# Counting columns by two digits ahead of an on-chip edge sort, with the degrees counted inside the sort's sweep

## What was changed

The column totals no longer come from the degrees. VectorE splits each edge's column number into two digits (25 and 16 values) and makes their one-hots for 28 tiles at a time, TensorE multiplies them into a histogram of 25 x 16 counts per side, and the counts go out to HBM and back in another layout. The sweep of ranks follows at once. In it, one tile behind the ranks, TensorE counts the degrees from the same column one-hots and from partition one-hots that ScalarE makes alone (GpSimd makes no distances any more); VectorE makes no second set of column one-hots, and it sends rows to GpSimd in groups of 16. The layernorm beside the sweep is spread over the tiles of a group: squares and the normalising relu are done by ScalarE, eight calls of 64 columns each, and the result stays in the accumulator. The tables of steps are made after the second group, the small products of weights behind the sweep. Behind the sweep the degrees give their inverse roots, VectorE scales the accumulator in 14 wide pieces, each is stored to t_g0, and the first pass starts from a buffer of zeros, so that the accumulator isn't cleared.

```diff
+GT = ETILES // CHUNKS
+OHS = 4
+CH, CL, HIST = 25, 16, 28
 EPS = 1e-5
 
...
+                if not (isinstance(n, int) and n + 2 >= CHUNKS):
+                    e.dma_start(X0[h], chunk_of(per_partition(x_in), n + 2)).then_inc(x_in_loaded[h], 16)
...
+            for k in range(WIDES):
+                e.wait_ge(wide_made, k + 1)
+                e.dma_start(per_partition(t_g0)[:, k * WE:(k + 1) * WE], acc[:, k * WE:(k + 1) * WE]).then_inc(wide_stored, 16)
...
+            step(v.tensor_copy(ti, r_m))
+            v.tensor_scalar(ed_i, ti, CL - 1, None, ALU.bitwise_and)
+            step(v.tensor_scalar(ti, ti, 4, None, ALU.logical_shift_right))
+            v.tensor_copy(digits[0].rearrange("p s t -> p (s t)"), ti)
+            step(v.tensor_copy(digits[1].rearrange("p s t -> p (s t)"), ed_i))
+            e.wait_ge(const_in, 16 * 4)
+            for k in range(ETILES // HIST):
+                h = k % 2
+                wait_past(e, hist_mm, HIST * (k - 1))
+                for ohs, n, digit in ((hist_hi[h], CH, digits[0]), (hist_lo[h], CL, digits[1])):
+                    v.tensor_tensor(ohs.rearrange("p (t s n) -> p t s n", s=2, n=n),
+                                    iota16[:, 0:n].unsqueeze(1).unsqueeze(1).to_broadcast([P, HIST, 2, n]),
+                                    digit[:, :, k * HIST:(k + 1) * HIST].rearrange("p s t -> p t s").unsqueeze(3).to_broadcast(
+                                        [P, HIST, 2, n]), ALU.is_equal).then_inc(hist_oh, 1)
+            v.scalar_tensor_tensor(t1, r_m, float(P), q_p, ALU.mult, ALU.add).then_inc(ends_known, 1)
+            v.tensor_tensor(upper16[:, :], ones16, lower16, ALU.subtract)
+            e.wait_ge(hist_mm, ETILES)
+            v.tensor_copy(hist_sb[0:2 * CH, :], PS[0:2 * CH, 3584:3584 + 2 * CL]).then_inc(dve_prep, 1)
...
-            def degree_tile(t, h):
-                for s in range(2):
-                    wait_past(e, deg_mm, 2 * (t - 2) + s + 1)
-                    v.tensor_scalar(oh_m[h][s], iota16[:, 0:COLS], r_m[:, ds(t + s * ETILES, 1)], None,
-                                    ALU.is_equal).then_inc(deg_oh, 1)
...
+            e.wait_ge(counts_in, 32)
+            v.tensor_reduce(total[:, 0:2], both(col_n), AX.X, ALU.add).then_inc(dve_prep, 1)
...
+            def step_tables():
...
+            def column_onehots(t, u):
+                for s in range(2):
+                    v.tensor_scalar(oh_c[s][u % OHS], iota16[:, 0:COLS], r_m[:, ds(t + s * ETILES, 1)], None,
+                                    ALU.is_equal).then_inc(rk_oh, 1)
...
+                for u in range(GT):
+                    t = g * GT + u
+                    if not (last and u == GT - 1):
+                        column_onehots(t + 1, u + 1)
+                    for s in range(2):
+                        e.wait_ge(rk_low, 2 * t + s + 1)
+                        v.tensor_tensor_reduce(PS[:, 2048 + 512 * s:2048 + 512 * s + COLS], PS[:, 512 * s:512 * s + COLS],
+                                               oh_c[s][u % OHS], 1.0, 0.0, ALU.mult, ALU.add,
+                                               posf[:, s * GT + u:s * GT + u + 1]).then_inc(rk_pick, 1)
+                    if u in (1, 4, 5, 7):
+                        first_vector(e, g, c, m, u, link)
...
+                wait_past(e, sent[c], 16 * 2 * GT * m)
+                v.scalar_tensor_tensor(row_i[c], pos_lo, float(ETILES), pos_hi, ALU.mult,
+                                       ALU.add).then_inc(rk_row, 1)
...
+            column_onehots(0, 0)
+            links = group(0, 0, 0)
+            group(0, 1, links)
+            step_tables()
+            with e.Fori(1, CHUNKS // 2) as m:
+                for c in range(2):
+                    group(m, c, (2 * m + c) * links)
+            group(CHUNKS // 2, 0, (CHUNKS - 1) * links)
...
+                step(v.tensor_copy(deg[:, s * COLS:(s + 1) * COLS], PS[:, 1024 + s * 512:1024 + s * 512 + COLS]))
+            step(v.tensor_tensor(deg_sum, deg[:, 0:COLS], deg[:, COLS:], ALU.add))
+            v.tensor_scalar(maxdeg[:, :], deg_sum, 1.0, None, ALU.max).then_inc(dve_prep, 1)
...
+            step(v.reciprocal(dinv[:, :], rdeg[:, :]))
+            step(v.tensor_scalar(deg_sum, deg_sum, 1.0, None, ALU.is_ge))
+            step(v.tensor_tensor(dinv[:, :], dinv[:, :], deg_sum, ALU.mult))
+            for k in range(WIDES):
+                wide = acc[:, k * WE:(k + 1) * WE].rearrange("p (c d) -> p c d", d=D)
+                v.tensor_tensor(wide, wide, dinv[:, k * WIDE:(k + 1) * WIDE].unsqueeze(2).to_broadcast([P, WIDE, D]),
+                                ALU.mult).then_inc(wide_made, 1)
...
+            mean, var, rstd, root = stat[0]
+            x, here = X0[h], chunk_of(acc, n)
+            if u == 1:
+                e.wait_ge(x_in_loaded[h], 16 * (j + 1))
+                v.tensor_reduce(mean, c3(x), AX.X, ALU.add).then_inc(centered, 1)
+            elif u == 4:
+                e.wait_ge(squared, n + 1)
+                v.tensor_reduce(var, c3(SQ0), AX.X, ALU.add).then_inc(var_ready, 1)
+            elif u == 5:
+                e.wait_ge(root_ready, n + 1)
+                link(v.reciprocal(rstd, root))
+                v.scalar_tensor_tensor(var, mean, -1.0 / D, rstd, ALU.mult, ALU.mult).then_inc(rstd_there, 1)
+            elif u == 7:
+                e.wait_ge(normalised, n + 1)
+                wait_past(e, first_stored[h], 16 * j)
+                v.scalar_tensor_tensor(R0[h], here, 1.0 / 3.0, x, ALU.mult, ALU.add).then_inc(v1_done, 1)
...
-                wait_past(e, deg_row, k - 1)
-                e.activation(sq[w], diff[w], ACT.Square).then_inc(deg_sq, 1)
-
-            def onehot_rows(k, w):
-                e.wait_ge(deg_sq, k + 1)
-                wait_past(e, deg_mm, 4 * (k - 1))
-                e.activation(oh_p[w], sq[w], ACT.Relu, scale=-1.0, bias=ones32).then_inc(deg_row, 1)
...
+            def row_square(t, u):
+                wait_past(e, deg_row, t - 1)
+                for s in range(2):
+                    ins = e.activation(sq_p[u % 2][:, s * P:(s + 1) * P], iota16[:, 0:P], ACT.Square, scale=-1.0,
+                                       bias=q_p[:, ds(t + s * ETILES, 1)])
+                ins.then_inc(deg_sq, 1)
+
+            def row_onehot(t, u):
+                e.wait_ge(deg_sq, t + 1)
+                wait_past(e, deg_mm, t - 1)
+                e.activation(oh_p[u % 2], sq_p[u % 2], ACT.Relu, scale=-1.0, bias=ones32).then_inc(deg_row, 1)
+
+            def first_scalar(n, h, u):
+
+                mean, var, rstd, root = stat[0]
+                if u == 2:
+                    e.wait_ge(centered, n + 1)
+                    for k in range(CC):
+                        at = slice(k * D, (k + 1) * D)
+                        ins = e.activation(SQ0[:, at], X0[h][:, at], ACT.Square, scale=-float(D), bias=mean[:, k:k + 1])
+                    ins.then_inc(squared, 1)
+                elif u == 4:
+                    e.wait_ge(var_ready, n + 1)
+                    e.activation(root, var, ACT.Sqrt, scale=1.0 / D ** 3, bias=eps0_sb).then_inc(root_ready, 1)
+                elif u == 6:
+                    e.wait_ge(rstd_there, n + 1)
+                    for k in range(CC):
+                        ins = e.activation(chunk_of(acc, n)[:, k * D:(k + 1) * D] if isinstance(n, int) else
+                                           acc[:, ds(n * CE + k * D, D)], X0[h][:, k * D:(k + 1) * D], ACT.Relu,
+                                           scale=rstd[:, k:k + 1], bias=var[:, k:k + 1])
+                    ins.then_inc(normalised, 1)
+
+            def group(m, c):
+                g = 2 * m + c
+                for u in range(GT):
+                    t = g * GT + u
+                    if not isinstance(t, int) or t + 1 < ETILES:
+                        row_square(t + 1, u + 1)
+                    row_onehot(t, u)
+                    first_scalar(g, c, u)
+                wait_past(e, sent[c], 16 * 2 * GT * m)
+                for s in range(2):
+                    n = GT * pay_n[s]
+                    e.copy(pring[s][c], pays[s][:, ds(g * n, n)]).then_inc(rk_pay, 1)
...
+            e.wait_ge(dve_prep, 6)
+            e.activation(rdeg[:, :], maxdeg[:, :], ACT.Sqrt).then_inc(act_prep, 1)
...
+            for c in range(2):
+                e.wait_ge(sent[c], 16 * 2 * GT * ((CHUNKS + 1 - c) // 2))
+            e.dma_start(tabs_sb, tab_s.rearrange("(p a) f -> p (a f)", p=P)).then_inc(tab_in, 16)
...
+            for t in range(ETILES):
+                h, u = t // HIST % 2, t % HIST
+                if u == 0:
+                    e.wait_ge(hist_oh, 2 * (t // HIST + 1))
+                mm(PS[0:2 * CH, 3584:3584 + 2 * CL], hist_hi[h][:, u * 2 * CH:(u + 1) * 2 * CH],
+                   hist_lo[h][:, u * 2 * CL:(u + 1) * 2 * CL], start=(t == 0), stop=(t + 1 == ETILES)).then_inc(hist_mm, 1)
...
+            def tile(t, u):
+
+                for s in range(2):
+                    if not (isinstance(t, int) and t == 0):
```

(217 more changed lines are left out.)

338 lines of the change are left out of this document (79 added, 259 removed).

## The program it belongs to

```python
def _layernorm(x, axis=-1, eps=1e-05):
    m = jnp.mean(x, axis=axis, keepdims=True)
    v = jnp.var(x, axis=axis, keepdims=True)
    return (x - m) / jnp.sqrt(v + eps)
...
        ei = jnp.concatenate([adj_t, adj_t[::-1, :]], axis=1)
        row, col = (ei[0], ei[1])
        deg = jax.ops.segment_sum(jnp.ones_like(col, dtype=x.dtype), col, num_segments=n)
        deg_inv_sqrt = jnp.where(deg > 0, jax.lax.rsqrt(deg), 0.0)
        w = deg_inv_sqrt[row] * deg_inv_sqrt[col]
        out_ls = []
        cur = x
        for _ in range(num_layers):
            out_ls.append(cur)
            msg = w[:, None] * cur[row]
            cur = jax.ops.segment_sum(msg, col, num_segments=n)
        return jnp.mean(jnp.stack(out_ls), axis=0)
...
    edge_index = jnp.stack([src, dst])
    h = jnp.maximum(_layernorm(x, axis=-1), 0.0)
    x = x + _L0_gnn_ref(h, edge_index, 3)
```

## Baseline

| | us |
|---|---|
| median of 3 runs | 7743.92 (7742.94 to 7747.1) |
| the profiled execution's own time | 7746.9 |
| its span in the profile | 7745.1 |
| TensorE busy | 5092.9 (66%) |
| GpSimd busy | 4830.5 (62%) |
| VectorE busy | 3761.2 (49%) |
| ScalarE busy | 2098.6 (27%) |

### Its profile

The page is one execution under the profiler, slowest core; times in us unless marked ns, Lnnn a source line. Parts: engine busy times, 40 slices in busy tenths (PEclk is TensorE's granted clock), DMA queues, the critical chain, the costliest instruction groups (busy, mean ns, idle before and its releaser), DMA issues. The chain is left out here.

```text
span 7745.1 us, 121466 instructions
## 1 busy us (share of the span) xinstructions
PE 5092.9 (66%) x24388; PEld 4204.7 (54%) x24389; DVE 3761.2 (49%) x6999; ACT 2098.6 (27%) x5799; POOL 4830.5 (62%) x5002
## 2 busy tenths in 40 slices
PE   5654555477767677777555556976777776677776
PEld 1211111166666666665333335976677665667766
DVE  9988888622222222228566675363223228323422
ACT  6700000011222111225455553152112114222322
POOL 5557777577776777775677773006753770675476
PEclk8767676655555555558777676565557559556655
DMA  0011111111122111114211111131124115112422
GB/s 21 0 31 40 44 40 40 36 27 27 41 53 51 27 27 27 27 27 159 67 38 38 37 38 45 38 111 49 27 80 153 27 27 175 46 27 67 116 52 52
DMA packets 350854, 397.51 MB, mean 51 GB/s; under 512 B 160304, under 2 KB 168240, under 8 KB 350448
## 3 DMA queue, kind: packets, MB, share of 16 engines
q1 hardware_dynamic: 186064, 238.95, 9.6%
q0 software_dynamic: 150528, 131.36, 9.2%
q10 hardware_dynamic: 14112, 25.70, 0.9%
HBM read 211.57 MB, written 182.44 MB: 51 GB/s over the span
## 5 line engine op out<-in xcount | busy, mean ns | idle before, releaser
L775 PE MATMUL PS<-work 128*128 x14112 | 3110.9, 422 | 1214.5 <-DVEq L759 1214.5
L775 PEld LDWEIGHTS PS<-work 128*128 128x128 f32 x14112 | 3039.5, 332 | 1290.0 <-issue 1290.0
L750 DVE TENSOR_TENSOR work<-iota,PS 128x1024 f32<-128x1024 f16 x882 | 1076.8, 1221 | 3239.4 <-issue 1448.9
L727 POOL DMA_INDIRECT work<-t_g,work x1568 | 1480.1, 944 | 553.7 <-issue 477.1
L727 POOL DMA_INDIRECT work<-t_y,work x784 | 740.0, 944 | 911.5 <-DMA work<-idx_d 673.2
L727 POOL DMA_INDIRECT work<-t_s,work x784 | 740.1, 944 | 598.1 <-DMA work<-idx_s 359.8
L942 PE MATMUL PS<-vmix,work 128*128 128x192 bf16 (+1 forms) x2352 | 496.4, 373 | 357.7 <-ACT work L965 352.5
L555 PE MATMUL PS<-work,upper 128*128 128x392 f16 x782 | 348.9, 446 | 494.6 <-DVE work L420 487.7
L555 PEld LDWEIGHTS PS<-work,upper 128*128 128x128 f16 x782 | 79.0, 101 | 871.7 <-DVE work L420 871.7
L1385 PE MATMUL PS<-w_sb,work 128*128 128x128 f32 x3528 | 463.1, 285 | 82.5 <-ACT work L1446 70.9
L942 PEld LDWEIGHTS PS<-vmix,work 128*128 128x128 bf16 x2352 | 279.2, 131 | 434.8 <-ACT work L965 387.1
(11 more groups left out here) (193 smaller groups left out, 4988.3 us busy)
## 6 DMA issues: line engine op xcount, KB each, us to landing
work<-r SPq DMA_DIRECT2D x196, 256.0 KB, 2.9
r<-work SPq DMA_DIRECT2D x147, 256.0 KB, 2.8
work<-t_g,work POOLq DMA_INDIRECT x1568
t_y<-work SPq DMA_DIRECT2D x98, 256.0 KB, 2.1
t_s<-work SPq DMA_DIRECT2D x98, 256.0 KB, 2.3
work<-in_x SPq DMA_DIRECT2D x49, 256.0 KB
t_g<-work SPq DMA_DIRECT2D x49, 256.0 KB, 2.0
t_g<-work ACTq DMA_DIRECT2D x49, 256.0 KB
```

The costliest lines, as they stand in the source:

```text
L727: e.indirect_dma_start(out=rows[:, (k * BT + u) * D:(k * BT + u + 1) * D], out_offset=None, in_=q.table, in_offset=bass.IndirectOffsetOnAx ...
L750: nc.vector.tensor_tensor(onehot[w].rearrange("p (u k) -> p u k", u=GS), iota16[:, 0:P].unsqueeze(1).to_broadcast([P, GS, P]), key_bank(q) ...
L775: ins = nc.tensor.matmul(PS[:, ds(at[GS + u], D)], onehot[w][:, u * P:(u + 1) * P], rows[:, ds(at[u], D)], start=False, stop=True, skip_gr ...
```

## Expected

GpSimd's 784 sends were taken to set the sweep's pace. An earlier start, stalls and a shorter tail, 333 - 15 + 20, were put at about 335 us saved, giving 7405 us, range 7350 to 7510.

## Measured

The edit saved 4.7% of the run time.

| | before | after |
|---|---|---|
| time, us (median of 4 runs) | 7745.51 (7742.94 to 7749.97) | 7383.7 (7380.25 to 7385.45) |
| ratio of the times | | 0.9532, 95% interval 0.9521 to 0.9544 |
| span of the profiled execution, us | 7745.1 | 7383.6 |

The change takes 361.8 us off. The timeline of the changed kernel shows where (start us, us, engine, line, operation). Its first three lines are the digit one-hots, the counts of both digits leaving PSUM and the column counts back from HBM (the line that answers to the first of the earlier trace rows); then come the first column one-hots of the sweep, GpSimd's first and last send, and the first gather of the message pass.

A forecast was written before the change was run, and what follows sets the result against it.

The forecast's parts named there:

- The start: Ahead of GpSimd's first send: without the degree sweep in the chain, first payload near 97 us, 333 us earlier.
- The sweep: Rank sweep: all other engines stay under GpSimd's 20.3 us per group, so its length is kept, plus 15 us.
- Barely: In the sweep: VectorE, TensorE and ScalarE stay only just under GpSimd's 20.3 us per group of 16 sends.
- the stall term: In the sweep: 15 us added for stalls between engines.
- Behind the last send: Clear of 21 us goes, 14 scalings and 12.8 MB of stores come, partly hidden: about as late or 20 us sooner.
- The sum: Whole kernel: 333 - 15 + 20, written as about 335 us saved.
- The strongest rival: In the sweep: three engines wait in turn, 8 us more per group, 390 us, about 7800 us; slower given 0.02.

## Looking back

### Why the prediction was right, and which of its steps missed

The main cause: the degree count no longer stands ahead of the sort's sends. GpSimd's first send starts at 96.25 us instead of 430.56, 334.3 of the 361.8 us. Two runs show that this start is paid one for one. With the histogram made twice the first send came 34.9 us later and the time rose by 34.7 us; with the degree work taken out of the sweep and run ahead of it, the first send came 475.6 us later and the kernel took 7852.13 us, 468 us more than the changed kernel and 112 us more than the kernel before, run beside it. So it is the place of the work that pays, not a cheaper way to count the degrees: ScalarE's share of that was in fact dearer than before, 1.28 us a tile (two squares of 0.391 and a relu of 0.494) where it was 0.68 (0.629 and 0.721 for two tiles).

Point by point:

- The start. Forecast was a first send near 97 us, 333 us sooner; it came at 96.25. The parts were 15.2 us to load and divide (15 forecast), 35.5 us of digit one-hots (40), 3.8 us from the counts in SBUF to the counts back from HBM (8), some 18.6 us of prefix work (13), 4.5 us of ranks (5) and 17.2 us for the first group (16). The errors of single parts, up to 6 us, cancelled; that the sum came within 1 us is in part luck. The forecast also took loading and dividing to be as long as before, and it was not: the first one-hots of the kernel before started at 29.42 us, of the changed kernel at 15.22, 14.2 us sooner. The lines show the division of the edges, then the first one-hots, of the kernel before, and the same division in the changed kernel, which loads the edges first, waits for no more than them, and leaves the copies of the payload to ScalarE:

```profile
13.55 0.57 DVE L259 CAST acc<-acc 128x784 f32<-128x784 int32 x1 [4.71 <-DMA acc<-in_attr]
...
29.42 2.58 DVE L297 TENSOR_SCALAR work<-iota,acc 128x392 bf16<-128x392 f16 x4
```
```profile
3.80 0.57 DVE L324 CAST acc<-acc 128x784 f32<-128x784 int32 x1 [2.64 <-DMA acc<-in_dst]
```

  So of the 334.3 us, 14.2 lie ahead of the one-hots, 312.2 in the histogram that replaces the degree sweep (from the first one-hots to the copy of the column counts out of PSUM, 37.0 us instead of 349.1), and 8.0 between that copy and the first send. No run takes the first and the last of these back alone.
- The sweep. Forecast was that GpSimd's sends keep the pace, "barely", with 15 us added for stalls between the engines. The first half was right; the stall term is the step that missed: the sweep took 1031.4 us from the first to the end of the last send, 1031.8 before, 0.4 us less instead of 15 more. "Barely" was too tight as well: VectorE worked 16.2 us of a group's 20.4 us, ScalarE was busy 660 of 987 us, and VectorE stood 204.6 us in 42 waits for sends to land. Without any degree work the time was 7379.92 us, hardly less; with the norm's two wide steps back on VectorE it was 7387.5 us, hardly more. That these two steps moved to ScalarE is no part of the gain.
- That the sweep kept its length to 0.4 us is luck: two effects of about 10 us cancelled, and the forecast had neither. In the sweep of the kernel before, 85 of the 784 sends took 1.1 to 1.5 us where most take 0.97, together 20.6 us more than at 0.97; in the changed kernel 28 did, 9.8 us more. But 14 sends at its end took 1.63 to 2.36 us under VectorE's wide scalings, 10.0 us more. With the scalings cut to one column in 28 the sends took 1020.7 us. The trace of the kernel before points to what made the 85 sends longer, though no run isolates it: 84 of them start while VectorE is within one of the norm's wide steps with two inputs in SBUF (centring, scaling with relu, residual), and the more of the step is left, the longer the send. With 0.25 us left it took 1.10 us, with 0.44 us 1.28, with 0.57 us 1.42; of the 65 sends that start within the norm's sums, which have one input, none took 1.1 us. One such step and one such send:

```profile
436.94 0.69 DVE L1144 SCALAR_TENSOR_TENSOR work<-work,st 128x512 f32<-128x512 f32 x1
437.19 1.28 POOL L611 DMA_INDIRECT tab_d<-work  x1 [0.30 <-issue]
```

  In the changed kernel 25 of the 28 start within the one wide step of this kind that is left in the sweep, the residual. How many sends are caught hangs on where the steps fall between the sends too: with two of the steps back on VectorE 31 sends were long, 10.5 us more.
- Behind the last send. Forecast was up to 20 us sooner, by the clear of 21 us that goes, with scalings and stores partly under the last sends. It was 25.5 us: the clear took 20.96 us and 5.29 us of gap went with it, which the forecast had not counted, and the scalings, from 1083.85 us on, and their stores were under way while GpSimd still sent, until 1127.60. With the clear put back the time was 7411.67 us, 28.0 us more, and the stretch was 60.2 us long again.
- The sum. 333 - 15 + 20 is 338, not the "about 335" that was written, which changes nothing in the range. The measured gain was some 24 us above that: 15 by the stall term, 5.5 behind the last send, and the rest in single us.
- The strongest rival, three engines one tile apart that hold each other up by 8 us a group, did not come. The rank and degree matmuls took 0.37 to 0.39 us each in their rows, overlapping, and TensorE was busy 582 of 987 us.

That GpSimd's sends are held up by VectorE is what the Trainium skill, "SBUF — State Buffer", section "Who interferes with whom", leads one to look for: a VectorE instruction with two inputs in SBUF contends with a GpSimd instruction that reads SBUF, and the ports that they share are an exclusive lock. The trace agrees for the scalings, whose two inputs are the accumulator and the inverse roots: one send passed for each scaling, 1.63 us and 0.30 us of issue, 1.93 us, beside 27.18 / 14 = 1.94 us for a scaling, and the sends were back at 0.96 us right behind the last one.

### What to carry to other kernels

Ask what the bound stage really needs before it can start, and whether a cheaper way to just that exists: here the sort needed 392 column totals a side, not 50,000 degrees, and a histogram by two digits gave them in about 41 us. Then fill the idle time of the other engines under the bound stage: work that cost 468 us ahead of the sends cost 7 us beside them. Before an engine inside such a stage is relieved, read whether it waits for the bound one; VectorE did here for 205 us, and two steps of each group moved away from it gained 3.8 us. But read also whether the rows of the bound engine grow beside what another engine does: VectorE's wide scalings made 14 sends 10 us longer in all, though nothing waited for VectorE there.

### What the runs showed of the hardware that was not expected

- VectorE's multiplications of 128 x 1792 in f32 with two inputs in SBUF brought GpSimd's indirect sends from 0.97 to 1.63 us, one send for each multiplication; the stores of 896 KB that ran in the same stretch did not: without the wide multiplications most sends beside the stores took 0.97 to 1.03 us. In the kernel before, a send that started within a wide two-input step of 128 x 512 in f32 lasted 1.10 us with 0.25 us of the step left and 1.42 us with 0.57 us left.
- The clear of 128 x 25088 f32 has a gap of 5.29 us ahead of it in both kernels that contain it, put down to issue; with it the clear costs 26.3 us for 20.96 us of work.
- TensorE's granted clock in the sweep was 0.82 with the degree matmuls in it (2317 matmuls from 96 to 1083 us) and 0.65 without (1549); both are means over its two levels (1.2 and 2.4 GHz). The rank matmul took 0.383 us in its row in the changed kernel and 0.452 us in the kernel before, where the sweep's granted clock was 0.68.
